# First expert layer's routing taken batch by batch into the loop of the first attention, and TensorE's pieces for the next batch put ahead of each unit's wait for its difference

## The chip, the cores and the metric

The kernel runs on one core of one Trainium2 chip. The core has five engines with a queue of instructions each: TensorE (PE; its weight loads are shown apart, as PEld), VectorE (DVE), ScalarE (ACT), GpSimd (POOL) and SyncE (SP), which here only issues DMAs. The engines run on their own and wait for one another by semaphores. The metric is device time in microseconds. Three runs of the kernel before gave 2910.13, 2917.26 and 2923.85 us; the median is 2917.26.

## The reference

Two transformer layers on x of 8 x 512 tokens by 256 features, float32, with a normalisation after each sum. The change concerns the first layer's attention and the routing of its experts:

```python
scores = jnp.einsum('bhtd,bhsd->bhts', q, k) / SCALING       # 4 maps of 512x512 a sequence, in 2 pairs
probs = jax.nn.softmax(scores, axis=-1)
diff = probs[:, :, 0] - lam * probs[:, :, 1]                  # the difference of a pair's two maps
attn = jnp.einsum('bhts,bhsd->bhtd', diff, v)                 # then RMS norm, subln weight, wout
...
x = _layernorm(x + attention)
scores = jax.nn.sigmoid(xf @ gate_w.T)                        # 16 experts in 4 groups of 4
group_scores = jax.lax.top_k(sg, 2)[0].sum(axis=-1)           # a group's two best
_, gidx = jax.lax.top_k(group_scores, 2)                      # the two best groups
tw, ti = jax.lax.top_k(masked, 2)                             # the two best experts in them
tw = tw / (tw.sum(axis=-1, keepdims=True) + 1e-20)            # their shares
out = shared + sum(combine[:, e:e+1] * (silu(xf @ w1[e]) @ w2[e]) for e in range(16))
x = _layernorm(x + out)
```

The second layer (causal attention with 16 heads, then 64 experts of which 8 are taken) is not touched.

## The kernel before

Four stages follow one another: the first attention (`differential_attention`, L134), the first expert layer with its routing ahead (`layer0_experts`), the second attention with its routing inside the loop over batches (`attend_and_route`, L1288), and the second expert layer. The order of work on each engine is written out by hand, as one function per engine; nothing is planned by a scheduler.

**The first attention** goes over 8 batches of 512 tokens. A batch has 8 units (2 pairs of maps by 4 tiles of 128 queries). For a unit TensorE makes the scores (L218, three products of high and low parts for each of two maps), VectorE takes their maxima (L472), ScalarE the two exponentials (L424), and VectorE a reciprocal (L479), a coefficient (L481) and the difference (L486). TensorE transposes the difference (L297) and ScalarE copies it out (L406). After unit 5's transposes the first pair is weighed with the values (L232; the second pair after unit 7); ScalarE squares the result (L411) and VectorE weights it (L491). After the last unit follow the sums of squares (L322) and the outputs (L334).

Into this the neighbouring batches are woven. While batch b is attended, TensorE makes the values and the projections of batch b+1: in `ahead`, one piece behind each of the first four units' transposes, around unit 7, and the rest in `go_on`. VectorE turns projections into rotated queries and keys (products with the rope table, L508; GpSimd's sum, L636; high parts on ScalarE, low parts on VectorE, L541). Batch b-1 is normalised (GpSimd's part at L121), and its result is transposed (`result_T`, L268) and kept as a high part (ScalarE) and a low part (VectorE, L502). Batches 1 to 6 run in a hardware loop (`with pe.Fori(1, B - 1)`, L364 on TensorE), batches 0 and 7 are written out ahead of it and behind it. On SyncE the 4 MB of x (L199) are loaded behind the weights and the constants, then each batch's `x_in`. VectorE waits for the constants once, `dve.wait_ge(s.const_loaded, 80)`, before L591: five DMAs of 16 counts each.

**The first routing** is a block of its own behind the attention. All 4096 tokens go through it step after step: logits as `[expert, token]` (six matmuls of 512 columns a batch), transposed back (L715), one sigmoid, the choice of groups and experts on VectorE in steps linked one by one (L837, L879), transposes of the shares, and four stores to DRAM (L763) that write each expert's row 11 times, in the form in which the expert layer reads it. Then `expert_layer` (L888) starts: its load of shares is 512 KB at a time, and VectorE multiplies by a share at L1181.

**The second attention** serves as a comparison below: its loop holds a routing of 66 columns by the same kind of small steps (L1956 the maxima of eight, L1961 a masked product); L1934 makes the low parts of its result, and L1242 is the first of the second experts' block.

Of the kernel before, what the change touches and what calls it, by code (L numbers as in the profile page):

```python
# [133 lines left out]
def differential_attention(nc, keep, x_dram, xT_dram, w_dram, rope_dram, lam_dram, subln_dram, ident_dram):  # L134


    with ExitStack() as ctx:
        def sb(name, shape, dt=F32):
# [6 lines left out]
        lam_prod = sb("lam_prod", [P, 2, HALF])  # L145
# [4 lines left out]
        ident = sb("ident", [P, P])  # L150
# [10 lines left out]
        next_v = sb("next_v", [P, QT, D])  # L161
        neg_max = sb("neg_max", [P, UN, 2])
# [4 lines left out]
        diff = sb("diff", [P, 2, T])  # L167
        lam_in = diff[:, 0, 0:4 * HALF].rearrange("p (i h) -> p i h", i=4)
        diffT = sb("diffT", [P, PAIRS, QT, T])
        square = sb("square", [P, PAIRS, T])  # L170
# [14 lines left out]
            y_ready z_half xnT_ready xT_hi xT_lo xn_free held""")  # L185
# [4 lines left out]
        def _(sp):  # L190
# [9 lines left out]
            with sp.Fori(1, B) as b:  # L200
                sp.wait_ge(s.x_lo, b)
                sp.dma_start(x_in[:], xT_dram[:, :, ds(b * T, T)]).then_inc(s.x_loaded, 16)

        @block.tensor
        def _(pe):
# [79 lines left out]

            def attend(b, last_too, more):
# [52 lines left out]
            def go_on(b):  # L339
# [18 lines left out]
            pe.wait_ge(s.const_loaded, 80)  # L358
            pe.wait_ge(s.consts_set, 2)
            pe.wait_ge(s.v_copied, 2)  # L360
            first_scores(0)
            attend(0, False, True)
            go_on(0)
            with pe.Fori(1, B - 1) as b:  # L364
                attend(b, True, True)
                go_on(b)
            attend(B - 1, True, False)
            square_sums(B - 1)
            outputs(B - 1, range(QT))
            for i in range(2):  # L370
                result_T(B - 1, i)

# [1852 lines left out]
```

## Time and profile before

| | us |
|---|---|
| median of three runs | 2917.26 |
| the profiled execution's own time | 2913.7 |
| its span in the trace | 2912.0 |
| TensorE busy | 2517.4 (86%) |
| VectorE busy | 1640.8 (56%) |
| ScalarE busy | 1215.5 (42%) |
| GpSimd busy | 640.7 (22%) |

The profile's times count from the start of the span. The first attention fills it up to 426.4 us; in its loop one batch is one period. Busy shares are of the whole span and so mix stages: in the attention TensorE and VectorE are both busy most of the time, in the expert layers TensorE nearly always, in the routing stage no engine.

### The profile page before, as it was taken

The page shows a single profiled execution, that of the slowest core. Times are in us where ns is not written, and L with a number is a line of the kernel's source. Part 1 is how long each engine was busy: PE and PEld are TensorE (multiplying, and loading weights), DVE is VectorE, ACT ScalarE, POOL GpSimd, SP SyncE. Part 2 cuts the span into 40 slices and gives each one's busy share as a digit, 9 for nine tenths or more (in the row PEclk, how much of TensorE's full clock was granted, in tenths as well). Part 3 has the DMA queues.
Part 4 walks back from the last instruction along what each step waited for, and adds up shares of the span by engine and source line. Part 5 has one row for each costly group of instructions (what it writes and reads, how often), then busy time and mean ns, then how long its engine had stood idle before and what let it go on. Part 6 is the DMA issues. An engine that isn't in the chain of part 4 may idle for free. (4 is left out here: it accounts for less than half of the span.)

```text
span 2912.0 us, 42971 instructions
## 1 busy us (share of the span) xinstructions
PE 2517.4 (86%) x11856; PEld 1869.0 (64%) x11856; DVE 1640.8 (56%) x3758; ACT 1215.5 (42%) x2416; POOL 640.7 (22%) x792
## 2 busy tenths in 40 slices
PE   7888862999999985877887766999999999999997
PEld 5566542877777763443443334888788878887886
DVE  5878753667676765666666643444544454445444
ACT  4444421555555541544444432334343333433442
POOL 1122210000000001323333321333233323333332
PEclk9998976999999995778778877999999999999998
DMA  2000004555555535434433413333343333333332
GB/s 111 15 7 14 0 10 57 147 132 129 131 127 126 129 88 137 116 99 111 112 96 96 119 34 92 111 110 112 91 128 113 114 107 112 111 108 109 113 110 77
DMA packets 117343, 281.16 MB, mean 97 GB/s; under 512 B 23336, under 2 KB 24360, under 8 KB 116600
## 3 DMA queue, kind: packets, MB, share of 16 engines
q1 hardware_dynamic: 117240, 280.01, 35.3%
q8 instruction: 38, 0.62, 0.1%
q14 instruction: 65, 0.53, 0.1%
HBM read 237.19 MB, written 34.11 MB: 93 GB/s over the span
## 5 line engine op out<-in xcount | busy, mean ns | idle before, releaser
L1268 POOL TENSOR_TENSOR moe1e_scaled<-moe1e_silu,moe1e_share 128x512 f32<-128x512 f32 x256 | 332.2, 1298 | 717.6 <-ACT moe1e_silu L1129 717.6
L1176 DVE TENSOR_TENSOR moe1e_act<-ps,moe1e_scaled 128x512 f32<-128x512 f32 x264 | 182.4, 691 | 494.1 <-POOL moe1e_scaled L1268 494.1
L1031 PE MATMUL ps<-xT_high,moe1e_guh 128*128 128x512 f32 (+1 forms) x1056 | 413.2, 391 | 17.2 <-DVE moe1e_gul L1163 15.9
L1031 PE MATMUL ps<-xT_low,moe1e_guh 128*128 128x512 f32 (+1 forms) x1056 | 411.6, 390 | 0.0
L1031 PE MATMUL ps<-xT_high,moe1e_gul 128*128 128x512 f32 (+1 forms) x1056 | 411.4, 390 | 0.0
L1145 ACT CAST moe1e_acth<-moe1e_act 128x512 fp32r<-128x512 f32 x264 | 164.2, 622 | 480.4 <-DVE moe1e_act L1176 480.4
L1901 DVE CUSTOM_DVE_ANT_0 ps<-ps,c_causal 128x384 f32<-128x384 f32 (+3 forms) x512 | 241.9, 512 | 179.9 <-PE ps L1527 169.1
L1780 ACT ACTIVATE c_probs<-ps 128x512 f32<-128x512 f32 (+1 forms) x384 | 189.9, 525 | 234.3 <-PE ps L1540 232.8
L1031 PEld LDWEIGHTS ps<-xT_high,moe1e_guh 128*128 128x128 f32 x1056 | 198.7, 188 | 62.5 <-issue 18.8
L1129 ACT ACTIVATE moe1e_silu<-ps 128x512 f32<-128x512 f32 x264 | 157.9, 598 | 190.7 <-PE ps L1031 190.7
L1186 DVE TENSOR_TENSOR moe1e_actl<-moe1e_act,moe1e_acth 128x512 fp32r<-128x512 f32 x264 | 181.6, 688 | 95.2 <-ACT moe1e_acth L1145 94.9
L1031 PEld LDWEIGHTS ps<-xT_high,moe1e_gul 128*128 128x128 f32 x1056 | 198.7, 188 | 41.5
L1031 PEld LDWEIGHTS ps<-xT_low,moe1e_guh 128*128 128x128 f32 x1056 | 198.8, 188 | 41.1
L1527 PE MATMUL ps<-c_k_stack,c_q_stack 48*128 48x384 f32 (+3 forms) x512 | 172.2, 433 | 59.9 <-DVE c_row_max L1901 26.4
L1044 PE MATMUL ps<-moe1e_acth,moe1e_dh 128*128 128x512 f32 x528 | 207.0, 392 | 9.8 <-DVE moe1e_z L1193 8.4
L1044 PE MATMUL ps<-moe1e_acth,moe1e_dl 128*128 128x512 f32 x528 | 206.7, 391 | 0.0
L1044 PE MATMUL ps<-moe1e_actl,moe1e_dh 128*128 128x512 f32 x528 | 206.5, 391 | 0.0
L1527 PEld LDWEIGHTS ps<-c_k_stack,c_q_stack 48*128 48x128 f32 x512 | 97.8, 229 | 164.7 <-issue 101.8
L1186 DVE TENSOR_TENSOR moe0e_actl<-moe0e_act,moe0e_acth 128x512 fp32r<-128x512 f32 x192 | 137.7, 717 | 78.4 <-ACT moe0e_acth L1145 75.3
L1031 PE MATMUL ps<-xT_high,moe0e_guh 128*128 (+1 forms) x384 | 153.3, 399 | 32.9 <-DVE moe0e_gul L1163 30.9
L1181 DVE TENSOR_TENSOR moe0e_act<-moe0e_silu,moe0e_share 128x512 f32<-128x512 f32 x184 | 127.0, 690 | 95.8 <-ACT moe0e_silu L1129 76.8
L1540 PE MATMUL ps<-c_q_stack,c_k_stack 49*128 49x128 f32 (+3 forms) x512 | 169.4, 431 | 4.6 <-DMA c_q_stack<-peaks 3.7
(257 smaller groups left out, 5044.7 us busy)
## 6 DMA issues: line engine op xcount, KB each, us to landing
moe1e_share<-share SPq DMA_DIRECT2D x256, 256.0 KB, 3.7
moe1e_raw<-in_units SPq DMA_DIRECT2D x128, 384.0 KB, 3.0
moe0e_share<-share SPq DMA_DIRECT2D x92, 512.0 KB
moe0e_raw<-in_units SPq DMA_DIRECT2D x92, 256.0 KB, 3.7
parts<-c_high SPq DMA_DIRECT2D x64, 256.0 KB, 3.2
c_q_stack<-parts SPq DMA_DIRECT2D x64, 192.0 KB, 3.4
c_k_stack<-parts SPq DMA_DIRECT2D x64, 192.0 KB, 4.4
parts<-c_low SPq DMA_DIRECT2D x32, 256.0 KB, 3.3
```

Source lines behind the costliest of these rows:

```text
L1031: last = nc.tensor.matmul(ps[:, 2 * h + part, :], a, x[:, c, ds(blk * BLOCK + h * T, T)], start=c == 0 and n == 0, stop=c == DC - 1 and n ...
L1044: last = nc.tensor.matmul(ps[:, 4 + 2 * c + h, :], a, x, start=i == 0 and n == 0, stop=i == U - 1 and n == 2)
L1129: nc.scalar.activation(silu[:, h, :], ps[:, 2 * h, :], ACT.Silu).then_inc(s.silu_ready, 1)
L1145: nc.scalar.copy(acth[:, k, h, :], act_all[:, k, h, :]).then_inc(s.act_hi, 1)
L1176: nc.vector.tensor_tensor(act_all[:, k, h, :], ps[:, 2 * h + 1, :], scaled[:, h, :], ALU.mult)\
L1181: nc.vector.tensor_tensor(act_all[:, k, h, :], silu[:, h, :], shares[:, T * h:T * h + T], ALU.mult)\
L1186: nc.vector.tensor_tensor(actl[:, k, h, :], act_all[:, k, h, :], acth[:, k, h, :].bitcast(F32), ALU.subtract)\
L1268: nc.gpsimd.tensor_tensor(scaled[:, h, :], silu[:, h, :], shares[:, T * h:T * h + T], ALU.mult)\
L1527: return nc.tensor.matmul(ps[:, f % 3, col:col + P * (qt + 1)], q_stack[row:row + 3 * HD, j, P * qt:P * qt + P], k_stack[row:row + 3 * HD, ...
L1540: return nc.tensor.matmul(ps[:, 3 + f % 3, col:col + T - P * kt], k_stack[rows, j, P * kt:P * kt + P], q_stack[rows, j, P * kt:T], start=T ...
L1780: nc.scalar.activation(probs[:, (g + n) % 2, i ^ 1, 0:SIZE[n]], ps[:, 3 + f % 3, 0:SIZE[n]], ACT.Exp, scale=SCALE1).then_inc(s.exp_done, 1)
L1901: last = nc.vector.tensor_tensor_reduce(out=ps[:, f % 3, col:col + width], in0=ps[:, f % 3, col:col + width], in1=causal[:, T - width:T], ...
```

## The change

`differential_attention` now only keeps its arguments; `layer0_experts` calls `attend_and_route_groups`, which is the attention with the routing in it. Batch b-2 is routed while batch b is attended. `route_logits`, `share_groups` and `store_shares` are gone.

- TensorE makes the logits of batch b-1 and transposes the shares of batch b-2 between the sums of squares and the last two projections, and transposes the logits back ahead of the outputs. The pieces for the next batch, the first weighing and the result's transposes stand ahead of a unit's wait for its difference, not behind its transposes.
- ScalarE copies the transposed logits and the transposed shares, and makes exp(-logit) in place of the sigmoid.
- VectorE adds 1 and takes the reciprocal (`sigmoids`) after the maximum of unit 1, compares groups (`compare`) after that of unit 5, and makes the shares (`shares`) after that of unit 7. Two experts are found by one maximum of eight with the rest overwritten.
- GpSimd sums pairs and ranks groups, nine small steps at the start of its turn.
- SyncE stores one batch's shares (352 KB) per turn. It loads the router's weights behind x and counts them with the constants (96 in place of 80); the expert layer's first weights follow.
- Batch 1 is written out too, so the loop holds batches 2 to 6. `square`, the transposed logits and shares, the router's weights and `lam_prod` lie in parts of `diffT` and `diff`. The expert layer's wait for later stores is gone.

The core of the diff, engine by engine:

```diff
@@ SyncE
             sp.dma_start(keep.x[:], x_dram).then_inc(s.res_loaded, 16)
+            sp.dma_start(wr, router_dram[:, :, 0:E0]).then_inc(s.const_loaded, 16)
+            sp.dma_start(first.raw[:], first_dram).then_inc(first.loaded, 16)
...
+            with sp.Fori(2, B - 2) as b:
+                load_x(b + 2)
+                store_share(b - 2)
@@ TensorE
                     if more and u == UN - 1:
                         pe.wait_ge(s.exp_done, 2 * (UN * b + u))
                         project(b + 1, 1, 0, 0)
+                    if more:
+                        ahead(b + 1, u)
+                    if u == QT + 1:
+                        weigh(b, 0, more)
+                    if last_too and u in (4, 6):
+                        result_T(b - 1, u // 2 - 2, more)
                     pe.wait_ge(s.diff_ready, UN * b + u + 1)
...
                     last.then_inc(s.diffT_ready, 1)
-                    if more:
-                        ahead(b + 1, u)
-                    if u == QT + 1:
-                        weigh(b, 0, more)
-                    if last_too and u in (4, 6):
-                        result_T(b - 1, u // 2 - 2, more)
...
                 square_sums(b)
+                pe.wait_ge(s.diffT_copied, UN * (b + 1))
+                if logits:
+                    logits_forth(b - 1)
+                if shares:
+                    shares_forth(b - 2)
                 pe.wait_ge(s.proj_read, 8 * (b + 1) + 4)
                 for half in range(2):
                     project(b + 1, 3, half, half)
+                if logits:
+                    logits_back(b - 1)
                 outputs(b, range(QT))
@@ ScalarE
+            def go_on(b, logits, shares):
+                high_part(b + 1, 1)
+                if logits:
+                    copy_logits_T(b - 1)
+                if shares:
+                    copy_shares_T(b - 2)
+                high_part(b + 1, 2)
+                if logits:
+                    odds(b - 1)
+                high_part(b + 1, 3)
@@ VectorE
+                if u == 1:
+                    dve.wait_ge(s.ones_stored, 16 * B)
+                    dve.wait_ge(s.share_stored, 16 * max(b - 1, 1) if isinstance(b, int) else 16 * (b - 1))
                 nc.vector.scalar_tensor_tensor(diff[:, u % 2, :], probs[:, u % 2, 1, :], coef[:, u:u + 1],
...
                     if u < UN:
                         biases(b, u)
+                    if routed and u == 1:
+                        sigmoids(b - 2)
+                    if routed and u == 5:
+                        compare(b - 2)
+                    if routed and u == 7:
+                        shares(b - 2)
...
-            dve.wait_ge(s.const_loaded, 80)
+            dve.wait_ge(s.const_loaded, 96)
+            dve.wait_ge(s.rounded, 4)
+            nc.vector.tensor_tensor(wrl[:], wr, wrh[:].bitcast(F32), ALU.subtract).then_inc(s.w_lo, 1)
@@ GpSimd
-            def turn(b):
+            def turn(b, routed=True):
+                if routed:
+                    sum_pairs(b - 2)
+                    ranks(b - 2)
                 rotate(b + 1, 0)
```

TensorE in the body of the attention's loop, from the scores of unit 7 to the transposes of unit 6. `a_diff` is the difference, `a_diffT,a_v` the weighing of the first pair, `a_z` the result of the batch before. Before:

```order
L218 MATMUL ps<-a_high 128x512 x2
L218 MATMUL ps<-a_low,a_high 128x512 x2
L218 MATMUL ps<-a_high,a_low 128x512 x2
L297 MATMUL ps<-a_ident,a_diff 128x128 x4
L230 REGISTER_ALU
L232 MATMUL ps<-a_diffT,a_v 128x512 x4
L293 REGISTER_ALU
L297 MATMUL ps<-a_ident,a_diff 128x128 x4
L261 REGISTER_ALU
L84 REGISTER_ALU
L268 MATMUL ps<-a_ident,a_z 128x128 x4
```

The same engine and place in the changed kernel:

```order
L266 MATMUL ps<-a_high 128x512 x2
L266 MATMUL ps<-a_low,a_high 128x512 x2
L266 MATMUL ps<-a_high,a_low 128x512 x2
L278 REGISTER_ALU
L280 MATMUL ps<-a_diffT,a_v 128x512 x4
L353 MATMUL ps<-moe_ident,a_diff 128x128 x4
L309 REGISTER_ALU
L84 REGISTER_ALU
L316 MATMUL ps<-moe_ident,a_z 128x128 x4
L349 REGISTER_ALU
L353 MATMUL ps<-moe_ident,a_diff 128x128 x4
```

The weighing now stands ahead of unit 5's transposes and the result's transposes ahead of unit 6's; each unit's wait for its difference comes after them.

VectorE of the changed kernel from the maximum of unit 7 to the coefficient of unit 6, here in the last batch, which is written out; in the loop the same steps stand there. Before, behind the row of L472 stood one register instruction and then the rows of L479 and L481.

```order
L612 TENSOR_REDUCE a_neg_max<-ps 128x2
L707 SCALAR_TENSOR_TENSOR a_masked<-a_rank,a_score 128x64
L711 MAX a_top<-a_masked 128x8 x4
L713 MEMSET a_top 128x4x6
L715 MATCH_REPLACE a_marked<-a_top,a_masked 128x16 x4
L717 SCALAR_TENSOR_TENSOR a_marked<-a_marked,a_masked 128x64
L718 TENSOR_REDUCE a_total<-a_marked 128x4
L719 TENSOR_SCALAR a_total<-a_total 128x4
L720 RECIPROCAL a_total<-a_total 128x4
L721 TENSOR_TENSOR a_marked<-a_marked,a_total 128x64
L619 RECIPROCAL a_recip<-a_rowsum 128x1
L621 TENSOR_SCALAR a_coef<-a_recip,a_rowsum,a_neg_lam 128x1
```

Fifteen instructions stand between that maximum and unit 6's coefficient, eight of them followed by a wait for their own end.

SyncE at its start in the changed kernel, from the last constant that stood there before:

```order
L222 DMA a_wo<-in_w_attn 128x512
L223 DMA x_kept<-in_x 128x8192
L224 DMA a_diff<-in_router 128x2x16
L226 DMA moe_raw_first<-in_units 128x512
L230 DMA a_x_in<-in_xT 128x2x512
L241 DMA share<-a_diff 16x512 x8
L230 DMA a_x_in<-in_xT 128x2x512 x2
```

The router's weights and the first expert's weights stand between x and the second batch's `x_in`, which followed x at once.

## Rows read from the trace of the kernel before

**Rows 1.** Stages, in us from the span's start: busy time (instructions) by engine, clock, DMA.

```profile
426.40:484.20 57.80, 22.78 (x112) 16.60 (x112) 21.09 (x59) 11.52 (x19) 0.53 (x1) 0.71 0.22 32
484.20:509.00 24.80, 4.85 (x12) 3.56 (x13) 1.74 (x6) 3.24 (x6) 0.00 (x0) 0.57 0.88 120
509.00:1070.00 561.00, 542.09 (x2382) 442.14 (x2382) 367.61 (x681) 300.91 (x596) 14.81 (x9) 0.99 0.52 131
```

**Rows 2.** Timeline of VectorE and SyncE's queue: start, duration, line, tiles, idle before.

```profile
425.67 0.69 DVE L502 TENSOR_TENSOR xT_low<-ps,xT_high 128x512 fp32r<-128x512 f32 x1 [1.89 <-ACT xT_high L415]
472.19 11.72 SPq L763 DMA_DIRECT2D share<-moe_combT  x4
507.53 0.69 DVE L1181 TENSOR_TENSOR moe0e_act<-moe0e_silu,moe0e_share_first 128x512 f32<-128x512 f32 x1 [22.10 <-DMA moe0e_share_first<-share]
```

**Rows 3.** TensorE's sequencer at the attention's loop head: durations in ns, first and last start.

```profile
L364 PEldq FUSED_REGOPS  x6: 59/59/64, 76.0 to 321.5; - x6
```

**Rows 4.** Timeline of VectorE, batch 4 of the attention, from unit 7 on.

```profile
246.36 1.21 DVE L472 TENSOR_REDUCE a_neg_max<-ps 128x2 f32<-128x1024 f32 x1
250.66 0.75 DVE L491 TENSOR_SCALAR a_attnT<-ps,a_subln 128x512 f32<-128x512 f32 x1 [1.92 <-ACT a_square L411]
252.00 0.16 DVE L479 RECIPROCAL a_recip<-a_rowsum 128x1 f32<-128x1 f32 x1 [0.59 <-ACT a_probs L424]
252.50 0.75 DVE L486 SCALAR_TENSOR_TENSOR a_diff<-a_probs,a_coef 128x512 f32<-128x512 f32 x1
```

**Rows 5.** Timeline of TensorE at the same place.

```profile
253.31 0.65 PE L297 MATMUL ps<-a_ident,a_diff 128*128 128x128 f32 x4 [1.04 <-DVE a_diff L486]
```

**Rows 6.** Timeline of VectorE, from the second attention's end to its experts.

```profile
1761.72 0.69 DVE L1934 TENSOR_TENSOR xT_low<-ps,xT_high 128x512 fp32r<-128x512 f32 x1 [1.82 <-ACT xT_high L1820]
1777.92 0.07 DVE L1242 MEMSET moe1e_n_power<- 128x8 f32 x1 [5.30 <-PEq L78]
```

**Rows 7.** Timeline of VectorE: small steps of both routings.

```profile
452.37 0.71 DVE L837 TENSOR_TENSOR g_lead<-g_best 128x32 f32<-128x32 f32 x3
466.64 0.35 DVE L879 RECIPROCAL g_top<-g_top 128x32 f32<-128x32 f32 x1
1298.52 0.60 DVE L1956 MAX8 c_top<-c_expd 128x8 f32<-128x64 f32 x4
1300.29 0.43 DVE L1961 SCALAR_TENSOR_TENSOR c_shifted<-c_shifted,c_expd 128x256 f32<-128x256 f32 x1 [0.15 <-DVE c_shifted L1959]
```

**Rows 8.** Line 541's durations in ns; then timeline of VectorE and GpSimd.

```profile
L541 DVE TENSOR_TENSOR a_low<-a_prod,a_high x32: 678/681/1659, 19.2 to 368.9; 128x512 fp32r<-128x512 f32 x32
267.15 1.66 DVE L541 TENSOR_TENSOR a_low<-a_prod,a_high 128x512 fp32r<-128x512 f32 x1 [0.23 <-ACT a_high L384]
267.00 1.27 POOL L636 TENSOR_TENSOR a_prod<-a_prod 128x512 f32<-128x512 f32 x1 [0.53 <-DVE a_prod L508]
377.79 0.20 POOL L121 TENSOR_TENSOR a_n_var<-a_n_mv,a_n_eps 128x4 f32<-128x4 f32 x1 [9.75 <-DVE a_n_mv L115]
```

**Rows 9.** Timeline of TensorE in the routing stage, two turns of its loop.

```profile
437.11 0.60 PE L715 MATMUL ps<-moe_ident,moe0r_lt 128*128 128x128 f32 x4
438.93 0.60 PE L715 MATMUL ps<-moe_ident,moe0r_lt 128*128 128x128 f32 x4
```

**Rows 10.** Timeline of TensorE in batch 7; then busy times and clock of one stretch.

```profile
374.06 0.50 PE L218 MATMUL ps<-a_high 64*128 64x512 f32 x2 [2.32 <-ACT a_probs L424]
380.04 0.86 PE L297 MATMUL ps<-a_ident,a_diff 128*128 128x128 f32 x4 [3.14 <-DVE a_diff L486]
380.00:386.50 6.50, 5.32 (x21) 3.09 (x22) 5.87 (x13) 4.05 (x11) 1.04 (x1) 0.53 0.00 0
```

**Rows 11.** DMA issues with us to landing; landings of x_in; timeline of VectorE.

```profile
x_kept<-in_x SPq DMA_DIRECT2D x1, 4096.0 KB, 15.4
DMA to landing us min/median/max: 3.6/4.1/15.9
12.59 0.36 DVE L591 TENSOR_TENSOR a_lam_prod<-a_diff 128x64 f32<-128x64 f32 x2 [0.34 <-DMA a_wo<-in_w_attn]
```

More of the change, by code:

```diff
@@ L149, in differential_attention @@
         subln = sb("subln", [P, 1])
-        ident = sb("ident", [P, P])
+        ident = first.ident
         ones = sb("ones", [P, 1])
@@ L533, in attend, with link, wide, sigmoids @@
                 weighted(b, 1)
+            def link(r, n, instruction):
+                instruction.then_inc(s.route_step, 1)
+                hold(dve, s.route_step, STEPS * r + n, s.held)
+            def wide(a, n):
+                return a.unsqueeze(2).broadcast_to([P, QT, n])
+            def sigmoids(r):
+                dve.wait_ge(s.odds_ready, r + 1)
+                link(r, 1, nc.vector.tensor_scalar(scores_all, scores_all, 1.0, None, ALU.add))
+                nc.vector.reciprocal(scores_all, scores_all).then_inc(s.score_ready, 1)
@@ new lines, in compare @@
+            def compare(r):
+                hold(dve, s.sums_ready, r + 1, s.held)
+                link(r, 2, nc.vector.tensor_reduce(rank[:], pair_sums[:], AX.X, ALU.max))
+                one = rank[:].unsqueeze(3).broadcast_to([P, QT, GROUPS, GROUPS])
+                other = rank[:].unsqueeze(2).broadcast_to([P, QT, GROUPS, GROUPS])
+                nc.vector.tensor_tensor(leads[:, 0], other, one, ALU.is_gt)
+                nc.vector.tensor_tensor(leads[:, 1], other, one, ALU.is_ge).then_inc(s.compared, 1)
@@ new lines, in shares @@
+            def shares(r):
+                hold(dve, s.rank_ready, r + 1, s.held)
+                dve.wait_ge(s.combT_ready, r + 1)
+                link(r, 3, nc.vector.scalar_tensor_tensor(masked[:].rearrange("p t (g e) -> p t g e", g=GROUPS),
+                                                          rank[:].unsqueeze(3).broadcast_to([P, QT, GROUPS, PER_GROUP]), 2.0,
+                                                          score[:], ALU.is_lt, ALU.mult))
+                for t in range(QT):
+                    last = nc.vector.max(top8[:, t, :], masked[:, t, :])
+                link(r, 4, last)
+                link(r, 5, nc.vector.memset(top8[:, :, 2:8], -4.0))
+                for t in range(QT):
+                    last = nc.vector.match_replace(marked[:, t, :], top8[:, t, :], masked[:, t, :], -1.0)
+                link(r, 6, last)
+                link(r, 7, nc.vector.scalar_tensor_tensor(marked[:], marked[:], 0.0, masked[:], ALU.is_lt, ALU.mult))
+                link(r, 8, nc.vector.tensor_reduce(total[:], marked[:], AX.X, ALU.add))
+                link(r, 9, nc.vector.tensor_scalar(total[:], total[:], 1e-20, None, ALU.add))
+                link(r, 10, nc.vector.reciprocal(total[:], total[:]))
+                nc.vector.tensor_tensor(comb[:], marked[:], wide(total[:], E0), ALU.mult).then_inc(s.comb_ready, 1)
@@ L535, in split_x @@
+            STEPS = 10
             def split_x(b):
@@ L621, in _ @@
                 low_results(B - 1, i)
+            compare(B - 2)
+            shares(B - 2)
+            sigmoids(B - 1)
+            compare(B - 1)
+            shares(B - 1)
         @block.gpsimd
@@ L660, in _ @@
             finish(B - 2)
+            sum_pairs(B - 3)
+            ranks(B - 3)
             mean_roots(B - 1)
             finish(B - 1)
+            for r in (B - 2, B - 1):
+                sum_pairs(r)
+                ranks(r)
 First = namedtuple("First", "raw ident ident_dram loaded")
@@ L888, in expert_layer @@
-def expert_layer(nc, keep, units, gated, w_dram, share_rows, out_dram, first, later=None):
+def expert_layer(nc, keep, units, gated, w_dram, share_rows, out_dram, first):
     U, GC = units, (2 * D if gated else D)
```

357 lines of the change are left out of this document (152 added, 205 removed).

## The prediction, made blind

> **What bounds the kernel now.** I read the stage table first. The routing stage between attention and experts (426.4 to 484.2) keeps TensorE busy for 22.78 of 57.80 us, and the first 24.8 us of the expert layer for 4.85 [rows 1]. The queue of SyncE says why: the four stores of the shares hold it from 472.19 for 11.72 us, and VectorE multiplies by its first share only at 507.53, after 22.10 us of waiting for a DMA [rows 2]. From the last low part of the attention's result (425.67 + 0.69 = 426.36) to 507.53 pass 81.2 us in which little of the later work is done. That is what the change can win.
>
> The attention loop pays for it. Its period is (321.5 - 76.0) / 5 = 49.1 us [rows 3]. VectorE's rows of one batch show two halves. After the maximum of unit 7 (246.36 + 1.21) and a difference it idles 1.92 us before 250.66 and 0.59 before 252.00, and ends the last difference at 252.50 + 0.75 = 253.25; ahead of that, from the first maximum on, the timeline shows it full [rows 4]. TensorE waits 1.04 us for that last difference, at 253.31, and from there on sets the pace itself: projections, weighing, sums of squares, projections, outputs [rows 5]. So a batch is VectorE's up to the last difference and TensorE's after it. Work added to either half is paid for, except what fits into VectorE's idle 2.5 us between them.
>
> **Term 1, the routing stage: -48.7.** The stage's block goes, and its stores (four of 704 KB) leave batch by batch under the loop, 352 KB each. What stays behind 426.36 is a chain for batches 6 and 7. TensorE's transposes of batch 6's shares stand ahead of those of batch 7's logits, so first come batch 6's comparisons (1.0), GpSimd's ranks (1.9) and the shares (3.7): 6.6. Then transposes, two copies and the exponential: 2.1. Then batch 7: sigmoid 0.9, GpSimd's sums 1.1, comparisons 1.1, ranks 2.0, shares 3.8: 8.9. Then transposes, copy, the store with its landing, the change of block: about 7. That is 24.6 (the single prices are those of terms 2 and 3). The second attention's tail has the same kind of chain for one batch without a ranking of groups: 1777.92 - (1761.72 + 0.69) = 15.5 [rows 6]; with the 6.6 and 3 of GpSimd's steps added it gives 25.1. I take 25.5. Then the first share rows (512 KB) must land: 4 us at the 131 GB/s of the expert stage [rows 1] and some for the way, taken as 7 (5 to 9). So 81.2 becomes 32.5, with 28 to 40 as bounds.
>
> **Term 2, VectorE in the loop: +2.8 per batch.** Twenty instructions are added per batch, linked by waits. Prices: three 32-element steps take 0.71, a reciprocal of 32 elements 0.35, four maxima of 64 elements 0.60, and a linked step starts 0.15 us behind the one before [rows 7]. At 64 elements a step is then 0.2 to 0.25, the reciprocal some 0.5. Sigmoids (2 steps): 0.9. Comparisons (3): 0.95. Shares (15, with eight links): 3.7. Sum 5.55; 4.2 without gaps at the links, 6.8 with gaps of 0.25. Sigmoids and comparisons stand in VectorE's full half, so the maximum of unit 7 starts 1.85 later, at 248.2. Then follow that maximum 1.15, the shares 3.7, a difference 1.15, the weighted copy 0.7 and the last difference 1.15: it ends at 256.05 in place of 253.25. That is +2.8 (1.3 to 3.9).
>
> At this place a rule of the Trainium skill speaks against the change. Row first: L541, which subtracts two SBUF tiles, takes 681 ns in the middle and 1659 at most; a long one starts at 267.15, beside a GpSimd step that runs from 267.00 for 1.27 us [rows 8]. The Trainium skill (SBUF — State Buffer, Who interferes with whom) says that a VectorE instruction with two SBUF inputs and a GpSimd instruction that reads SBUF contend for one shared read interface; the trace agrees. By that rule each of the nine new GpSimd steps can hold up a difference, which has two SBUF inputs.
>
> In rows: a small GpSimd step takes 0.20, one of 512 elements 1.27 [rows 8], so the new ones (16 to 64 elements) take 0.23 to 0.33, and 3 us per batch with their gaps. Most run beside maxima, which read PSUM. I take nothing, and 1 us per batch as the upper end.
>
> **Term 3, TensorE in the loop: +2.0 per batch.** In the routing stage six matmuls of 512 columns and four transposes take 438.93 - 437.11 = 1.82 us at the full clock [rows 9]. The logits' matmuls (1.45) and the shares' transposes (0.55) stand between the sums of squares and the last projection, in TensorE's half: +2.0 (1.8 to 2.3). The transposes of the logits stand ahead of the outputs, where TensorE waits for VectorE anyway: 0.
>
> **Term 4, the clock: +2.3 per batch.** With its pieces ahead of the waits TensorE has done the first weighing and the result's transposes by about 250, and nothing else stands before unit 6's difference, which the shares hold back to 254. So it gets one gap of 4 us in place of several short ones. Batch 7 shows what gaps do: after 2.32 us of idle before 374.06 the clock stayed up; after 3.14 us before 380.04 it was 0.53 of full speed from 380 to 386.5, nearly all of it the lower level, 1.2 GHz [rows 10]. Some 6 us at half speed, with two projections and eight transposes on the path, lose about 2.5; I expect it nine times in ten (0 to 3.5).
>
> **Term 5, TensorE's pieces ahead of the wait: -1.2 in all.** The waits that they fill lie in VectorE's half and give nothing there. The first weighing ends 1.6 us earlier, but its square stands behind unit 5's copy on ScalarE, which is later now. That leaves about 0.6 in each of the two batches that route nothing, and nothing where the shares fill the gap.
>
> **Term 6, set-up: +9.6.** The router's weights are issued behind the 4 MB of x and belong to the constants that VectorE waits for (a count of 96 in place of 80). Before, VectorE went on at 12.59, when wo was there. x took 15.4 us to land, and the x_in issued behind it 15.9, against 4.1 in the middle of the first three [rows 11]: this queue serves in order. So the constants are complete at about 23, and the first products come 11 us later. TensorE has PSUM banks for two of the four projections, then it stalls for some 8 us and starts again at the lower clock, 1.6 more: +9.6 (7 to 12; about 1 if the small transfer overtakes).
>
> **Term 7, the last batch: +5.2.** VectorE's steps cost 2.3 there, and the logits of batch 6 with the shares of batch 5 ahead of the outputs 2.9, at the lower clock. Batch 1 also pays 1.5 for the logits of batch 0.
>
> **Sum.** Five batches (2 to 6) pay 2.8 + 2.0 + 2.3 = 7.1 each, 35.5. With 9.6 + 5.2 + 1.5 - 1.2 - 48.7 this is +1.9 us against the profiled execution's 2913.7 (its span is 2912.0). The runs' median lies 3.6 above that, at 2917.26; so I say 2919. With the batch terms at their lower ends (1.3 + 1.8 + 0 = 3.1) the sum is -18, at their upper ends (3.9 + 2.3 + 3.5 + 1 = 10.7) it is +20.
>
> **Rivals.**
> *The loop hides it (0.21).* The gap leaves the clock up, as 2.32 us did, and the small steps are cheap: 3.1 per batch, 2899. For it speaks VectorE's idle 2.5 us; against it, that VectorE has no other idle before unit 7.
> *GpSimd's steps lock VectorE (0.18).* Slower than before. They run beside differences, 1 us per batch is lost, the clock's loss is full, and each batch pays 10: the sum is +16, the time 2934. It decides from 9.7 us per batch on. For it: the 1659 ns; against it: one L541 in the batch is long, the others are not.
> *The constants don't wait for x (0.08).* Term 6 is about 1: 2910, not to be told from no change.
> *The stores still clog (0.03).* If the last two hold up the first share rows as the four did, term 1 shrinks to 35: 2933.
> The forecast itself, that gain and payment balance, has 0.50.
>
> **How the numbers follow.** 0.5% of 2917 is 14.6 us, about what a measurement of this kernel can tell from no change. Faster than that is only the first rival: 0.21. Slower are the lock and the clog, and 0.01 of the forecast's own case: 0.22. The rest is no change: 0.57. The range, 2899 to 2938, reaches to the first rival's time and just past the second's.
>
> **What the profile would show.** Term 1: no stage between attention and experts, and 28 to 40 us from the last low part to the first product with a share. Terms 2 to 4: a loop period of 55 to 57 us, no idle on VectorE before unit 6's difference, a gap of some 4 us on TensorE there, and the lower clock behind it. A period under 53 means the first rival, one over 59 the second. Term 6: VectorE's first step after the weights at about 23 us, released by a DMA. All of it is wrong if the period stays near 49 or the first share comes as late after the attention as before.

## The result, and the profile after

The changed kernel took 2908.14 us (median of 20 runs) against 2913.25 for the kernel before (20 runs): a ratio of 0.9967, 95% interval 0.9954 to 0.9981, so about 10 us faster (the medians lie 5.1 us apart, the means of the same runs 9.4). The prediction said 2919 from a sum of +1.9 us. Its range held the time; its direction, no change with a lean to slower, was wrong.

The two profiled executions end only 3.8 us apart (2912.0 and 2908.2), because what follows is noisy: from the first product with a share to the end, where the kernels of this study differ by one wait of the experts' loads only, it took 2396 to 2418 us from one profile to the next. The change is read better at that product. It stood at 507.53 [rows 2]; now it stands at 499.46, 8.1 us earlier. SyncE and VectorE of the changed kernel there (start, duration, line, tiles, idle before):

```profile
466.23 0.69 DVE L645 TENSOR_TENSOR xT_low<-ps,xT_high 128x512 fp32r<-128x512 f32 x1 [1.89 <-ACT xT_high L512]
491.89 0.73 SPq L999 DMA_DIRECT2D moe0e_share_first<-share  x1
499.46 0.69 DVE L1198 TENSOR_TENSOR moe0e_act<-moe0e_silu,moe0e_share_first 128x512 f32<-128x512 f32 x1 [6.69 <-DMA moe0e_share_first<-share]
```

The attention now ends at 466.23 + 0.69 = 466.92, 40.6 us later, and from there to the first share pass 32.5 us in place of 81.2. The stretches of this tail, as [rows 1] shows them before (busy time and instructions of PE, PEld, DVE, ACT, POOL; clock; DMA):

```profile
466.92:491.89 24.97, 5.28 (x18) 1.99 (x18) 6.68 (x47) 1.91 (x4) 3.53 (x14) 0.50 0.26 29
491.89:499.46 7.57, 4.62 (x12) 3.41 (x12) 0.53 (x3) 2.28 (x3) 0.00 (x0) 0.70 0.57 130
```

25.0 us of chain for the last batches and 7.6 for the share rows, where the prediction had 25.5 and 7.

So the gain of 48.6 came as forecast, and less of it was paid back. To see where, I cut each batch into three stretches: from the first maximum to the end of the last difference (A), from there to the sums of squares (B), from there to the next batch's first maximum (C). VectorE and TensorE in one batch of the changed kernel, which answer to [rows 4, 5]:

```profile
297.22 1.23 DVE L612 TENSOR_REDUCE a_neg_max<-ps 128x2 f32<-128x1024 f32 x1
325.83 0.75 DVE L629 SCALAR_TENSOR_TENSOR a_diff<-a_probs,a_coef 128x512 f32<-128x512 f32 x1
327.65 0.75 DVE L629 SCALAR_TENSOR_TENSOR a_diff<-a_probs,a_coef 128x512 f32<-128x512 f32 x1
351.76 1.23 DVE L612 TENSOR_REDUCE a_neg_max<-ps 128x2 f32<-128x1024 f32 x1
```

```profile
326.63 1.11 PE L353 MATMUL ps<-moe_ident,a_diff 128*128 128x128 f32 x4 [3.33 <-DVE a_diff L629]
327.97 0.63 PE L292 MATMUL ps<-a_xl,a_wh 128*128 128x512 f32 x1
339.32 1.84 PE L372 MATMUL ps<-a_ones,a_diffT 128*128 128x1 f32 x16
348.44 2.04 PE L384 MATMUL ps<-a_wo,a_attnT 128*128 128x256 f32 x8 [0.37 <-DVE a_z L766]
```

Here A is 328.40 - 297.22 = 31.18, B is 339.32 - 328.40 = 10.92, C is 351.76 - 339.32 = 12.44. Taken in this way from the timelines of all twelve kernels, as means over batches 2 to 6:

| kernel | A | B | C | batch | first share at | ratio to before (95%) |
|---|---|---|---|---|---|---|
| before | 28.87 | 8.18 | 11.81 | 48.86 | 507.53 | 1 |
| changed | 31.24 | 10.66 | 12.42 | 54.32 | 499.46 | 0.9967 (0.9954-0.9981) |
| e1 order alone, no routing | 27.72 | 8.18 | 11.92 | 47.83 | 501.02 | 0.9982 (0.9958-1.0005) |
| e2 before + matmuls | 28.86 | 8.19 | 12.30 | 49.35 | 506.83 | 1.0012 (0.9986-1.0037) |
| e3 router first | 31.24 | 9.14 | 12.43 | 52.81 | 480.77 | 0.9920 (0.9897-0.9942) |
| e4 both projections ahead | 31.23 | 9.71 | 12.43 | 53.38 | 493.14 | 0.9965 (0.9945-0.9985) |
| e5 shares back | 29.39 | 8.18 | 12.43 | 50.00 | 474.30 | 0.9899 (0.9860-0.9938) |
| e6 e3 + e5 | 29.39 | 8.18 | 12.43 | 50.00 | 462.83 | 0.9879 (0.9840-0.9918) |
| e7 changed, old order | 31.50 | 9.58 | 12.43 | 53.51 | 493.38 | 0.9942 (0.9919-0.9965) |
| e8 gap filled | 31.24 | 8.20 | 12.42 | 51.86 | 486.93 | 0.9902 (0.9864-0.9939) |
| e9 before, sums first | 28.86 | 8.19 | 10.78 | 47.83 | 501.59 | 0.9968 (0.9940-0.9997) |
| e10 e5, old order | 30.53 | 8.18 | 12.43 | 51.14 | 480.70 | 0.9923 (0.9894-0.9952) |

A is VectorE's full half (term 2 and the new order), B the clock's (term 4), C holds TensorE's part of the routing (term 3). A grew by 2.4, B by 2.5, C by 0.6, where the prediction had 2.8, 2.3 and 2.0.

A row of the table is one profiled execution. The changed kernel and e3 have the same loop, instruction for instruction, and their batches 2 to 6 differ by 7.6 us in all, nearly all of it in B. So a difference of that size in B, and in the first share through B, can come from the execution and not from the edit; A, and C where the clock stays up, repeat to about 0.1 from kernel to kernel where nothing was changed in them.

The loop's head, which [rows 3] gave 49.1, now gives (350.5 - 133.1) / 4 = 54.35:

```profile
L446 PEldq FUSED_REGOPS  x5: 59/59/64, 133.1 to 350.5; - x5
```

### The profile page after: what moved, and what is told of

Same layout as the page of the kernel before. It is cut to its first block and busy times, and to the rows that moved or that the text cites. A ratio compares the mean times of both kernels' runs of the same rounds, so it can differ in the third digit from the quotient of the medians.

```text
span 2908.2 us, 43360 instructions
## 1 busy us (share of the span) xinstructions
PE 2531.9 (87%) x11856; PEld 1873.6 (64%) x11856; DVE 1643.5 (57%) x3901; ACT 1210.7 (42%) x2422; POOL 660.3 (23%) x863
## 5 line engine op out<-in xcount | busy, mean ns | idle before, releaser
L1285 POOL TENSOR_TENSOR moe1e_scaled<-moe1e_silu,moe1e_share 128x512 f32<-128x512 f32 x256 | 332.3, 1298 | 717.6 <-ACT moe1e_silu L1146 717.6
L1162 ACT CAST moe0e_acth<-moe0e_act 128x512 fp32r<-128x512 f32 x192 | 119.1, 621 | 121.3 <-DVE moe0e_act L1198 120.9
```

Of the source, the lines that this page charges most:

```text
L1162: nc.scalar.copy(acth[:, k, h, :], act_all[:, k, h, :]).then_inc(s.act_hi, 1)
L1285: nc.gpsimd.tensor_tensor(scaled[:, h, :], silu[:, h, :], shares[:, T * h:T * h + T], ALU.mult)\
```

## The experiments

### C: where TensorE's part of the routing went

The two traces alone suggest a reason for the small C. In the kernel before, batch 4 (VectorE's low part and GpSimd's rotation there are in [rows 8]):

```profile
261.44 1.84 PE L322 MATMUL ps<-a_ones,a_square 128*128 128x1 f32 x16
269.78 2.60 PE L334 MATMUL ps<-a_wo,a_attnT 128*128 128x256 f32 x8 [1.86 <-DVE a_z L576]
274.00 1.22 DVE L472 TENSOR_REDUCE a_neg_max<-ps 128x2 f32<-128x1024 f32 x1 [0.47 <-PE ps L218]
```

TensorE waits 1.86 us between the first two output tiles and the other two, for VectorE's sums, and these stand behind the low part of 1.66 us. The work of the routing could fall into this wait. e2 puts it there alone, into the kernel before:

```diff
                 square_sums(b)
+                pe.wait_ge(s.diffT_copied, UN * (b + 1))
+                for n in range(6):
+                    nc.tensor.matmul(ps[0:E0, 4, :], wh[:, 0, 0, 0:E0], xh[:, 0, :], start=n == 0, stop=n == 5)
+                for t in range(QT):
+                    nc.tensor.transpose(ps[:, 5, P * t:P * t + P], xn[:, t, 0:P], ident[:])
                 pe.wait_ge(s.proj_read, 8 * (b + 1) + 4)
```

> The kernel before with six matmuls of 512 columns and four transposes added between the sums of squares and the last projections of batches 0 to 6, whose results nobody reads: TensorE's part of the routing by itself. The prediction (its term 3) says that TensorE sets the pace there: +2.0 us in each batch, the period goes from 48.9 to 50.9, 14 us in all, ratio 1.0048. The theory from the traces: behind the last projection the outputs of the kernel before wait 1.86 us for VectorE's sums, which wait for GpSimd's root and a low part of 1.66 us; 2.0 us more on TensorE ahead of that go into this wait, and the clock that fell in it stays up. Then the period changes by -0.3 to +0.3, ratio 0.9993 to 1.0007, and the low part behind the last product takes 0.68 us.

TensorE and VectorE of e2 in one batch:

```profile
212.61 1.55 PE L347 MATMUL ps<-a_xh,a_wh 128*16 128x512 f32 x6
214.01 0.60 PE L349 MATMUL ps<-a_ident,a_z 128*128 128x128 f32 x4
219.70 2.04 PE L334 MATMUL ps<-a_wo,a_attnT 128*128 128x256 f32 x8 [0.57 <-DVE a_z L581]
```

```profile
217.44 0.69 DVE L513 TENSOR_TENSOR a_prod<-ps,a_rope 128x512 f32<-128x512 f32 x1 [0.71 <-PE ps L244]
218.05 0.68 DVE L546 TENSOR_TENSOR a_low<-a_prod,a_high 128x512 fp32r<-128x512 f32 x1
```

The added rows are 2.0 us long, as priced; the projections behind them start 1.75 us later than before (3.45 us after the start of the sums of squares against 1.70), and C grows by 0.5 in the mean. The batch of the kernel before that is shown above is one in which the clock fell behind the wait (outputs 2.60, C 12.56); in the other four of batches 2 to 6 the outputs took 2.04 there too and C was 11.6, and against these C grows by 0.7. The wait for the sums is 0.57 in place of 1.86. The period of 49.35 lies just above the theory's 48.6 to 49.2 and far from the prediction's 50.9. Term 3 was about two thirds hidden.

The wait by itself would not have hidden it, because what TensorE waits for hangs on the same projections. VectorE's last product ahead of the third low part, in the kernel before:

```profile
266.23 0.69 DVE L508 TENSOR_TENSOR a_prod<-ps,a_rope 128x512 f32<-128x512 f32 x1 [0.71 <-PE ps L244]
```

Counted from the start of the sums of squares (261.44 before, 210.91 in e2), this product starts at 4.79 before and at 6.53 in e2, 1.74 later. Before, the low part then waits 0.23 for ScalarE's high part, starts 0.15 behind GpSimd's rotation and takes 1.66 [rows 8]; in e2 the high part is ready, the low part follows the product at once, ahead of the rotation, and takes 0.68. So VectorE's sums come only 0.45 later. Of the 1.74, 0.98 went because the low part no longer ran beside a rotation that had started first, and 0.31 in its earlier start.

e9 takes the wait away by other means, in the kernel before:

```diff
-                low_part(b + 1, 2)
                 sums(b, (0, 1))
+                low_part(b + 1, 2)
                 low_part(b + 1, 3)
```

> The kernel before with one pair of VectorE's steps in the other order in batches 0 to 6: the sums of the first two output tiles ahead of the third low part. Theory: in the kernel before, TensorE's outputs wait 1.86 us for these sums, which stand behind a low part of 1.66 us that runs beside GpSimd's rotation; this wait is what hides the routing's 2.0 us on TensorE. With the sums first, the wait falls under 0.7 us, the clock stays up behind it, and the period goes from 48.9 to 47.3 to 48: 6 to 11 us over the attention, ratio 0.996 to 0.998. Rival: the low part is on the path itself, since the next batch's first scores wait for the last low part, and the swap only moves the wait from the outputs to the scores: period 48.6 to 49.2, ratio 0.999 to 1.001.

```profile
214.28 1.89 PE L334 MATMUL ps<-a_wo,a_attnT 128*128 128x256 f32 x8
216.54 2.04 PE L334 MATMUL ps<-a_wo,a_attnT 128*128 128x256 f32 x8 [0.37 <-DVE a_z L576]
```

The wait of TensorE for the sums (a row of e9 above) fell to 0.37 and the batch to 47.83, within the theory's 47.3 to 48. But e9 does not tell the order from the meeting with GpSimd: behind the sums the low part comes after the rotation and takes 0.68 again, which is 0.98 less, and C fell by 0.85 against the batches with the clock up. That the sums stand first need not have given anything. In both kernels, where the clock stays up, VectorE runs without a wait from the first of these steps (low part or sum) to the next batch's first maximum, so C was set by VectorE's steps, one of them 0.98 too long; the prediction's first part had put it down to TensorE's own work.

### B: the clock behind the gap

In the changed kernel TensorE waits 3.33 us for unit 6's difference (326.63, above), and the matmuls behind it take 0.63 in place of 0.39 until 332.3. e8 fills the gap with work that nobody needs, in batches 1 to 6:

```diff
+                    if more and last_too and u == UN - 2:
+                        pe.wait_ge(s.diffT_copied, UN * b + u)
+                        for n in range(8):
+                            nc.tensor.matmul(ps[:, 5, :], wh[:, 0, 0, 0:P], xh[:, 0, :], start=True, stop=True)
                     pe.wait_ge(s.diff_ready, UN * b + u + 1)
```

> The changed kernel with eight matmuls of 512 columns more in batches 1 to 6, ahead of the wait for unit 6's difference, into a bank that nobody reads then: TensorE is busy for 1.9 us more of its 3.3 us of waiting, and no work is moved. It prices the clock by itself. Theory: with a wait of 1.4 us the clock stays at its upper level, projection 1 and the second weighing behind it run at 0.24 us per 512 columns in place of 0.43, and the period goes from 54.4 to 51.5 to 52.5 with more work on TensorE than before: 10 to 14 us, ratio 0.992 to 0.9935. Rival: the lower clock has nothing to do with this wait, the period stays at 54.4 (ratio 0.9967), and the slow stretch stands where it stood.

```profile
264.44 2.12 PE L352 MATMUL ps<-a_xh,a_wh 128*128 128x512 f32 x8 [0.24 <-ACT a_diffT L507]
267.55 0.66 PE L357 MATMUL ps<-moe_ident,a_diff 128*128 128x128 f32 x4 [0.98 <-DVE a_diff L633]
```

With the wait at 0.98 the granted clock is 1.00 from 264.44 to 279.36, and B is 8.20 in each of batches 2 to 6, what it was in the kernel before; A and C are unchanged. With eight useless matmuls per batch the first share comes 12.5 us sooner. The whole of term 4 is the clock.

A gap of this length does not always bring the clock down, however. e3 runs the same loop as the changed kernel, and in two of its five batches B is 8.20, in three 9.76. One of the two (TensorE's wait; then its stretch: busy times, clock):

```profile
206.68 0.66 PE L353 MATMUL ps<-moe_ident,a_diff 128*128 128x128 f32 x4 [3.35 <-DVE a_diff L629]
206.00:216.65 10.65, 9.97 (x41) 6.85 (x42) 6.41 (x11) 3.29 (x6) 1.26 (x1) 1.00 0.00 0
```

```profile
326.60:339.32 12.72, 12.69 (x41) 9.11 (x41) 5.85 (x10) 3.28 (x6) 1.26 (x1) 0.77 0.00 0
```

The same place, behind the same wait of 3.3 us: granted clock 1.00 there, 0.77 in the changed kernel. So B was 8.2, 9.8 or 10.9 with the same instructions. Where it was 10.8 to 10.9, unit 6's transposes at the end of the gap already took 1.11 us; where it was 9.8 they still took 0.66, and the clock fell only behind them. What sets the one or the other was not tried.

e4 used the gap for work that is needed: both halves of projection 1 ahead of the wait for unit 6's difference (one stood ahead of unit 7's, one behind its transposes).

```diff
-                    if more and u == UN - 1:
-                        pe.wait_ge(s.exp_done, 2 * (UN * b + u))
-                        project(b + 1, 1, 0, 0)
...
+                    if more and u == UN - 2:
+                        pe.wait_ge(s.exp_done, 2 * (UN * b + u + 1))
+                        project(b + 1, 1, 0, 0)
+                        project(b + 1, 1, 1, 1)
                     pe.wait_ge(s.diff_ready, UN * b + u + 1)
...
-                    if more and u == UN - 1:
-                        project(b + 1, 1, 1, 1)
```

> The changed kernel with both halves of projection 1 ahead of the wait for unit 6's difference, where TensorE is idle for 3.3 us; before, one stood ahead of the wait for unit 7's difference and one behind its transposes. Theory: the gap and the lower clock behind it are a cost of their own (term 4, 2.7 us per batch in the trace: from the end of the last difference to the sums of squares 10.9 us against 8.2 before). With 2.9 us of work in the gap the clock stays up and the second weighing follows unit 7's transposes at once: the period goes from 54.4 to about 51, 17 us in five batches, and about 1 us in batches 0 and 1: near 2890, ratio 0.991. Rival: VectorE is the bound from the shares on, the last difference stays where it is and its products behind it set the sums of squares: period not under 53.5, ratio 0.995 to 0.997. Third: the clock falls all the same, at another place: period 52 to 53.

```profile
320.74 0.66 PE L354 MATMUL ps<-moe_ident,a_diff 128*128 128x128 f32 x4 [0.56 <-DVE a_diff L628]
322.56 0.75 PE L354 MATMUL ps<-moe_ident,a_diff 128*128 128x128 f32 x4 [1.17 <-DVE a_diff L628]
324.18 6.47 PE L280 MATMUL ps<-a_diffT,a_v 128*128 128x512 f32 x8 [0.86 <-ACT a_diffT L502]
```

In one batch B was 7.89 and the period 51.5, as the theory said. In the other four B was 9.51 to 10.82. In all five TensorE has only two sets of transposes between three short waits (0.56, 1.17 and 0.86 here), and the weighing behind them takes 3.67 us in the one batch and 5.27 to 6.62 in the others, 6.47 here: the clock falls all the same, the third theory, though the mean period of 53.38 is above its 52 to 53. The first rival, VectorE as the bound, would give the ratio too; the batch of 51.5 speaks against it. The gap was shared out, not removed, and the ratio, 0.9965, is that of the change.

### A: VectorE's steps, and the order

e5 moves the shares to where VectorE waits:

```diff
-                    if routed and u == 7:
-                        shares(b - 2)
...
                     products(b + 1, 1, 1, 1)
+                if routed:
+                    shares(b - 2)
                 weighted(b, 1)
```

> The changed kernel with VectorE's fifteen steps of the shares moved from behind the maximum of unit 7 to behind the products of projection 1, ahead of the second weighted copy, where VectorE is idle for 3.37 us. Theory: the shares cost twice, 2.3 us per batch by making the last difference late (term 2) and 2.7 by TensorE's gap of 3.3 us ahead of unit 6's difference and the lower clock behind it (term 4); both go, and 3.6 us of shares in 3.4 us of idle time cost 0.3. The period goes from 54.4 to 49 or 50: 22 to 27 us in five batches, ratio 0.987 to 0.9895. Rival: the clock falls for another reason (the weighing and the transposes with their short waits) and only term 2 comes back: period 52, ratio 0.9925. Third: the steps delay the second weighted copy and the sums of squares by all of 3.6, and nothing is won: 0.996.

A falls by 1.85, B to 8.18, C stays: 50.00 per batch, 25.2 us earlier at the first share. Both prices that the shares had in the changed kernel go, the theory's case.

e7 and e10 give TensorE its old order back, with the shares where the change has them (e7) and where e5 has them (e10); e1 is the new order in the kernel before. The edit of e1 is the change's own on `attend`; e7 and e10 undo it.

> The kernel before with one part of the change alone: TensorE's pieces for the next batch, the first weighing and the result's transposes ahead of each unit's wait for its difference; the routing stays a stage of its own. The prediction (its term 5) says that the waits which they fill lie in VectorE's half: 0.6 us in each of 7 batches, 4 us in all, ratio 0.9986. The theory from the changed kernel's trace: its batches 0 and 1, which have the new order and no routing on VectorE, took 46.7 and 47.6 us from the first maximum to the next batch's first maximum, where the kernel before took 48.1 and 49.5; so 1.4 to 1.9 us in each of 7 batches, 10 to 13 us, ratio 0.9955 to 0.9966. If those two batches were short only because they started later, there is nothing: ratio 1.000.

VectorE of e1 in one batch, behind unit 7's maximum, where [rows 4] has waits of 1.92 and 0.59:

```profile
245.16 0.75 DVE L491 TENSOR_SCALAR a_attnT<-ps,a_subln 128x512 f32<-128x512 f32 x1 [1.03 <-ACT a_square L411]
246.49 0.16 DVE L479 RECIPROCAL a_recip<-a_rowsum 128x1 f32<-128x1 f32 x1 [0.58 <-ACT a_probs L424]
```

A is 1.15 shorter: the first weighing, and so its square, is done earlier, and VectorE's wait for it falls by 0.9. That is twice the 0.6 of the prediction's term 5 and less than the 1.4 to 1.9 that I had read off batches 0 and 1.

> The changed kernel with TensorE's old order: the pieces for the next batch, the first weighing and the result's transposes behind each unit's transposes of the difference. The prediction's term 5: nothing in the batches that route, 0.6 in batches 0 and 1, so 1.2 us slower. The theory from the order alone (batches 1 to 6 became 1.1 us shorter, batch 0 not): the new order is worth about 1 us in each of six batches here too, so batch 1 takes 49 in place of 47.6 and the period goes from 54.4 to 55.4: 6 us slower, ratio 0.9987. Rival: in the batches that route it is the new order that empties TensorE ahead of unit 6's difference; in the old one the result's transposes are left for later and the clock stays up: period 52 to 53.5, faster than the change, ratio 0.994.

```profile
272.60 0.66 PE L347 MATMUL ps<-moe_ident,a_diff 128*128 128x128 f32 x4 [2.41 <-DVE a_diff L629]
```

With the shares ahead of unit 6's difference A gains only 0.3 from the new order, and the wait for that difference is 3.33 with it and 2.41 without (the row above). The period, 53.51, is at the rival's upper end, and is 0.8 shorter than in the changed kernel, by B (9.58 against 10.66); but e3, with the new order, has a B of 9.14, and the intervals of the two ratios overlap. So that the new order costs time here is not shown; that it gives little is.

> The changed kernel with the shares moved to VectorE's idle time behind the products of projection 1, and with TensorE's old order. Theory: the new order cost 0.8 us per routed batch only because the shares stood ahead of unit 6's difference and TensorE had nothing left for that gap; without the gap the new order is worth the 1.1 us that it brought to the kernel before. So the period is 51 here against 50.0 with the new order, and the ratio 0.992 against 0.99. Rival: the new order costs in every batch that routes, whatever stands there, and the period is 49 to 49.5, ratio 0.988.

51.14 against 50.00: with the shares out of the way the order is worth 1.14, all of it in A, and B is 8.18 in both. Where the change put the shares, 0.3 of this was left (e7): one part of the change took away what the other gives.

### Set-up, and the best version

e3 swaps two DMA issues, so that the router's weights come ahead of x:

```diff
+            sp.dma_start(wr, router_dram[:, :, 0:E0]).then_inc(s.const_loaded, 16)
             sp.dma_start(keep.x[:], x_dram).then_inc(s.res_loaded, 16)
-            sp.dma_start(wr, router_dram[:, :, 0:E0]).then_inc(s.const_loaded, 16)
```

> The changed kernel with the router's weights loaded ahead of the 4 MB of x instead of behind it. The prediction's term 6: the constants are complete at about 12.6 again, and the set-up's 10.9 us that the changed kernel's trace shows (first maximum at 40.3 where it was at 29.5) are back: about 2898 us, ratio 0.9925 to the kernel before where the change has 0.9967. Rival: the constants then wait for another thing (a DMA of many small pieces, ScalarE's copy), and less than 3 us come back. A third: batches 0 and 1 ran shorter because they began late, and 3 of the 10.9 us are lost again.

VectorE and TensorE of the changed kernel, then VectorE of e3:

```profile
23.84 0.19 DVE L781 TENSOR_TENSOR a_wrl<-a_diff,a_wrh 128x32 fp32r<-128x32 f32 x1 [12.08 <-ACT a_wrh L488]
26.68 0.80 PE L292 MATMUL ps<-a_xh,a_wh 128*128 128x512 f32 x1 [8.42 <-DVE a_prod L651]
40.34 1.23 DVE L612 TENSOR_REDUCE a_neg_max<-ps 128x2 f32<-128x1024 f32 x1 [1.45 <-PE ps L266]
```

```profile
14.43 0.20 DVE L781 TENSOR_TENSOR a_wrl<-a_diff,a_wrh 128x32 fp32r<-128x32 f32 x1 [2.68 <-ACT a_wrh L488]
28.09 1.23 DVE L612 TENSOR_REDUCE a_neg_max<-ps 128x2 f32<-128x1024 f32 x1 [1.45 <-PE ps L266]
```

In the changed kernel VectorE's first step after the weights comes at 23.84 (about 23 was forecast; the row names ScalarE's copy of the router's weights, which waited for their DMA itself), TensorE stalls for 8.42 and the first maximum is 10.9 later than before (40.34 against 29.45); with the router first it is at 28.09. Batch 0 gives 1.2 of the 12.2 back (47.90 against 46.67). Another 7.6 came from the loop, nearly all in B, where the clock fell less often: so its 18.7 us at the first share are 11 of set-up and 7.6 of clock, and that the edit brought the clock's part is not shown.

e6 does both mends.

> Both mends at once: the router's weights ahead of x, and the shares behind the products of projection 1. The two lie in different stretches (set-up, loop), so by the theory their gains add: 9 to 16 us for the first (the run of it alone gave ratio 0.992 where the change has 0.9967), 22 to 27 for the second: ratio 0.982 to 0.985 to the kernel before. If the shares' rival holds, 0.988.

```profile
253.91 0.66 PE L353 MATMUL ps<-moe_ident,a_diff 128*128 128x128 f32 x4 [1.53 <-DVE a_diff L629]
256.62 0.21 DVE L707 SCALAR_TENSOR_TENSOR a_masked<-a_rank,a_score 128x64 f32<-128x64 f32 x1
260.15 0.74 DVE L634 TENSOR_SCALAR a_attnT<-ps,a_subln 128x512 f32<-128x512 f32 x1
224.46:274.48 50.02, 42.34 (x226) 28.59 (x222) 40.24 (x96) 23.42 (x54) 13.13 (x18) 1.00 0.10 18
```

The shares run from 256.62, ending in time for the second weighted copy (row L634), and the granted clock is 1.00 over the whole batch. The first share comes at 462.83, 44.7 us earlier than in the kernel before, and the measured ratio is 0.9879, where the theory had 0.982 to 0.985, which its interval just reaches. At the first share the two gains do not add in full (36.6 us against the changed kernel, where e3 and e5 have 18.7 and 25.2): e3's part holds 7.6 us of clock, and e5 has all of the clock already. Among the versions of this study its first share is the earliest; its ratio is not apart from those of e3, e5 and e8.

## Why the prediction was wrong

Its sum was +1.9 and the trace has -8.1. By its own steps, at the first share:

| step | forecast | measured |
|---|---|---|
| 1, routing stage | -48.7 | -48.6 (81.17 to 32.54) |
| 2 to 4, batches 2 to 6 | +35.5 | +27.3 (5 x 5.46) |
| of these 2, VectorE (A) | 5 x 2.8 | 5 x 2.4 |
| of these 3, TensorE (C) | 5 x 2.0 | 5 x 0.6 |
| of these 4, clock (B) | 5 x 2.3 | 5 x 2.5 |
| 6, set-up | +9.6 | +10.9 |
| 5 and batch 1's 1.5 | +0.3 | -3.3 (batch 0: -1.4, batch 1: -1.9) |
| 7, last batch | +5.2 | +5.7 |

**The step that failed is term 3.** "The logits' matmuls (1.45) and the shares' transposes (0.55) stand between the sums of squares and the last projection, in TensorE's half: +2.0 (1.8 to 2.3)." On TensorE it is near: in e2 the projections start 1.75 later. That the batch grows by as much is wrong: it grew by 0.5 in e2 (0.7 where the clock stayed up), and C by 0.6 in the change. The reading behind it was that TensorE sets the pace from the last difference on; but some eight microseconds after the start of the sums of squares, in the outputs, it waited 1.86 us for VectorE. The same term knew of a wait there (it prices the logits' transposes at 0, since "TensorE waits for VectorE anyway") and did not ask what its 2.0, which stand ahead of the same wait, do to it. They bring VectorE's low part out from beside GpSimd's rotation, 0.68 us in place of 1.66; the row of the 1.66 stood in the prediction's own rows [rows 8], read for what GpSimd's new steps might cost. With 7 us less for term 3 the forecast would have been -5.

**Term 5 and batch 1** account for another 3.6. The prediction said that the waits filled by the new order "lie in VectorE's half and give nothing there"; but VectorE's wait for the square hangs on the first weighing, and e1 shows 1.15 per batch. Of batch 1's 1.9, 1.3 are in A, and 0.6 are in C, where the clock had fallen in the kernel before; its logits cost 0.2 against a C of 11.6, and its low part is at 0.68 too. Batch 0 gained by a late start too: its A was 25.4 in the changed kernel and 26.8 in e3 with the same order; why was not tried.

**Term 2** was near: e7, with the old order, has 2.6 of the 2.8. **Term 4** had the place, the gap (3.3 us for 4) and the price (2.5 for 2.3), and e8 shows that it is the clock. It was taken as nearly certain ("nine times in ten"), and e3 kept the clock in two batches of five. **Term 6** had the mechanism and was 1.3 short.

Of the rivals, the loop hid part of the cost, but by another way than the first rival's: its clock stayed up and its steps were cheap, while here the clock fell and most of one term was hidden. The lock by GpSimd's steps did not show. Of a batch's eight differences one stands beside them and is 0.15 longer:

```profile
316.29 0.90 DVE L629 SCALAR_TENSOR_TENSOR a_diff<-a_probs,a_coef 128x512 f32<-128x512 f32 x1
316.32 0.32 POOL L855 TENSOR_TENSOR a_leads<-a_leads,a_ahead_of 128x64 f32<-128x64 f32 x1
```

Neither constants nor stores behaved as their rivals said (23.84 and 499.46, above). Of the signs named ahead, the period of 54.3 lies between "55 to 57" for the forecast and "under 53" for the first rival.

## What to carry to other kernels

Before extra work on an engine is counted as path, follow that engine to the end of the period, and follow what the work delays. A later wait takes the work up only as far as the thing waited for does not come later too: here it came 0.45 later and not 1.74, because a step of VectorE got clear of one of GpSimd. Where two edits are made at once, ask whether one takes away what the other gives: here reordering TensorE was worth 1.1 us per batch in VectorE's half by itself and 0.3 with the shares placed where they were. And look for the idle time of the engine that gets the work: the same fifteen steps cost 4.3 us per batch less a few rows further down.

## What the runs showed of the hardware that I had not expected

The third low part and GpSimd's rotation meet in the batches of both kernels, and only the order of their starts differs. In the kernel before, the rotation starts first (267.00) and takes 1.27 while the low part takes 1.66 [rows 8]; in the changed kernel the low part starts first:

```profile
346.45 0.68 DVE L731 TENSOR_TENSOR a_low<-a_prod,a_high 128x512 fp32r<-128x512 f32 x1
346.62 1.65 POOL L836 TENSOR_TENSOR a_prod<-a_prod 128x512 f32<-128x512 f32 x1 [2.26 <-DVE a_prod L651]
```

Now the low part takes its 0.68 and the rotation 1.65. The Trainium skill (SBUF — State Buffer, SBUF: two separate sides) says that of a VectorE instruction with two SBUF inputs and a GpSimd instruction that reads SBUF, whichever starts first has the shared port pair to its end and the other is blocked; these rows agree: the later one is longer by 0.98 for 1.12 of overlap (before), and by 0.38 for 0.51 (after). In the kernel before this hit the engine on the path, in the changed kernel the one beside it, and so TensorE's 1.7 us of added work lengthened the batch by only 0.7 (e2).

And filling a wait with matmuls that nobody needs made a kernel faster: e8 has 48 matmuls more than the changed kernel, and reaches its first share 12.5 us sooner; against e3, with the changed kernel's loop, its B is 0.9 shorter per batch.
